# Four message-passing layers: keeping three DVE intermediates in PSUM between two DVE operations

## What was changed

Three intermediate results no longer go to SBUF. In phase_c the product L1507 is written back into its own bank BK[b], and the scan reads it from there; MS remains for elu in layer 0 alone. TensorE's project waits for the scan (ag) where it waited for the product (ms), since the bank is in use longer, and layer 0's wait for the transposes (tp) moves from the product to elu. In phase_relations z is written over the transposed sums in BK[2 + b]; the statistics, ACT's scaling and the multiplication by gamma read it there, and the multiplication writes HD in SBUF. TensorE's turn waits for that multiplication (zt) where it waited for z. In phase_last the scaled rows go to bank BK[5] (NEWP), beta is added there in place from its SBUF copy be3b, and only the last operation writes NEW in SBUF; the wait for the scatters moves to that operation, and the scaling waits for the previous chunk's last operation, as NEWP is one buffer. The copy of beta to PSUM is gone.

```diff
--- before.py
+++ after.py
@@ -1363,9 +1363,9 @@
         OLDW = F if l == 0 else F + 1
         OLD = [take(G * OLDW).rearrange("p (g f) -> p g f", f=OLDW) for _ in range(2)]
         NEW = [take(G * (F + 1)).rearrange("p (g f) -> p g f", f=F + 1) for _ in range(2)]
-        MS = [take(CH) for _ in range(2)]
         AG = [take(CH) for _ in range(2)]
         if l == 0:
+            MS = [take(CH) for _ in range(2)]
             ZM, ZE, ZR = ([take(CH) for _ in range(2)] for _ in range(3))
         assert a[0] <= 10240
         old_rows, new_rows = {0: (D0, T2), 1: (T2, T2)}[l]
@@ -1436,7 +1436,7 @@
                 def project(n, k):
                     b, q = half(n, k)
                     c = k * 4 + n
-                    at_least(te, ms, c - 1)
+                    at_least(te, ag, c - 1)
                     te.matmul(BK[b][:, :], weights[:, :], HT[:, bass.ds(c * CH, CH)], start=True, stop=True).then_inc(hp, 1)
 
                 def body(k, j):
@@ -1491,6 +1491,7 @@
                     c = k * 4 + n
                     dve.wait_ge(ze, c + 1)
                     dve.wait_ge(zr, c + 1)
+                    at_least(dve, tp, c - 1)
                     dve.scalar_tensor_tensor(MS[b], ZE[b], -1.0, ZR[b], ALU.add, ALU.add).then_inc(el, 1)
 
                 def body(k, j):
@@ -1502,9 +1503,7 @@
                     dve.wait_ge(hp, c + 1)
                     dve.wait_ge(ab_ld[b], q * 64 + 64)
 
-                    if l == 0:
-                        at_least(dve, tp, c - 1)
-                    dve.tensor_tensor(MS[b], BK[b][:, :], AB[b], ALU.mult).then_inc(ms, 1)
+                    dve.tensor_tensor(BK[b][:, :], BK[b][:, :], AB[b], ALU.mult).then_inc(ms, 1)
                     if ph is not None:
                         dense_dve_first(dve, ph, j, k)
                     dve.wait_ge(ms, c + 1)
@@ -1516,7 +1515,7 @@
                         at_least(dve, tp, c - 1)
                     if not first:
                         dve.wait_ge(ag, c)
-                    dve.tensor_tensor_scan(AG[b], CU[b], MS[b], 0.0 if first else AG[1 - b][:, CH - 1:CH],
+                    dve.tensor_tensor_scan(AG[b], CU[b], BK[b][:, :], 0.0 if first else AG[1 - b][:, CH - 1:CH],
                                            ALU.mult, ALU.add).then_inc(ag, 1)
                     if l == 0:
                         dve.wait_ge(ag, c + 1)
@@ -1592,6 +1591,7 @@
 
         TYS = [take(CH // 2, 1).bitcast(BF16) for _ in range(2)]
         TY = BK[4]
+        Z = [BK[2 + i][:, :].rearrange("p (g f) -> p g f", g=G) for i in range(2)]
         RS = [take(CH) for _ in range(2)]
         CU = [take(CH // 2).bitcast(BF16) for _ in range(2)]
         OLD = [take(G * (F + 1)).rearrange("p (g f) -> p g f", f=F + 1) for _ in range(2)]
@@ -1691,7 +1691,7 @@
                     b, q = half(n, k)
                     c = k * 4 + n
                     te.wait_ge(ag, c + 1)
-                    at_least(te, z, c - 1)
+                    at_least(te, zt, c - 1)
                     for g in range(G):
                         last = te.transpose(BK[2 + b][:, g * P:(g + 1) * P], AG[b][:, g * P:(g + 1) * P], ident[:, :])
                     last.then_inc(tp, 1)
@@ -1767,7 +1767,7 @@
                     c = k * 4 + n
                     act.wait_ge(nz, c + 1)
                     for g in range(G):
-                        last = act.activation(HD[b][:, g, :], HD[b][:, g, :], ACT.Identity, bias=NZ[:, g:g + 1], scale=RZ[:, g:g + 1])
+                        last = act.activation(Z[b][:, g, :], Z[b][:, g, :], ACT.Identity, bias=NZ[:, g:g + 1], scale=RZ[:, g:g + 1])
                     last.then_inc(vz, 1)
 
                 chunks(act, body)
@@ -1787,10 +1787,10 @@
                     c = k * 4 + n
                     dve.wait_ge(tp, c + 1)
                     dve.wait_ge(hd, c + 1)
-                    dve.tensor_tensor(HD[b], BK[2 + b][:, :].rearrange("p (g f) -> p g f", g=G), HD[b], ALU.add).then_inc(z, 1)
+                    dve.tensor_tensor(Z[b], Z[b], HD[b], ALU.add).then_inc(z, 1)
                     dve.wait_ge(z, c + 1)
                     for g in range(G):
-                        last = dve.bn_stats(BNZ[:, 0, g, :], HD[b][:, g, :])
+                        last = dve.bn_stats(BNZ[:, 0, g, :], Z[b][:, g, :])
                     last.then_inc(bz, 1)
                     dve.wait_ge(bz, c + 1)
                     for g in range(G):
@@ -1811,7 +1811,7 @@
                     b, q = half(n, k)
                     c = k * 4 + n
                     dve.wait_ge(vz, c + 1)
-                    dve.tensor_tensor(HD[b], HD[b], g2b[:, :].unsqueeze(1).broadcast_to([P, G, F]), ALU.mult).then_inc(zt, 1)
+                    dve.tensor_tensor(HD[b], Z[b], g2b[:, :].unsqueeze(1).broadcast_to([P, G, F]), ALU.mult).then_inc(zt, 1)
                     at_least(dve, new_st[b], q * 16)
                     dve.wait_ge(zt, c + 1)
                     dve.wait_ge(xb, c + 1)
@@ -1931,8 +1931,7 @@
             ("weights_loaded", "mask_loaded", "rows_loaded", "rows_scattered"))
         sb_ld = [sem(f"l_self_loaded{i}") for i in range(2)]
         sq, nb = sem("l_squares"), sem("l_plus_beta")
-        bp = sem("l_beta_in_psum")
-        BE = BK[4][:, 0:F]
+        NEWP = BK[5][:, :].rearrange("p (g f) -> p g f", g=G)
         (hd, xh, sm, gs, gd, mp, sp_, so, ag, qq, sd, rz, o, nw) = (sem(f"l_{n}") for n in
             ("h_dst", "x_plus_h", "both_summed", "s_weighted", "d_weighted", "messages", "self_message", "self_evacuated", "summed",
              "centred", "std", "rstd", "scaled", "rows_new"))
@@ -2087,10 +2086,10 @@
                     c = k * 4 + n
                     dve.wait_ge(sd, c + 1)
                     dve.reciprocal(RZ[:, 0:4], SD[:, 0:4]).then_inc(rz, 1)
-                    at_least(dve, sc[b], q * 64)
+                    at_least(dve, nw, c)
                     dve.wait_ge(rz, c + 1)
                     for g in range(G):
-                        last = dve.scalar_tensor_tensor(NEW[b][:, g, :], QL[b][:, g, :], RZ[:, g:g + 1],
+                        last = dve.scalar_tensor_tensor(NEWP[:, g, :], QL[b][:, g, :], RZ[:, g:g + 1],
                                                         g3c, ALU.mult, ALU.mult)
                     last.then_inc(o, 1)
 
@@ -2098,10 +2097,11 @@
                     b, q = half(n, k)
                     c = k * 4 + n
                     dve.wait_ge(o, c + 1)
-                    dve.tensor_tensor(NEW[b], NEW[b], BE.unsqueeze(1).broadcast_to([P, G, F]), ALU.add).then_inc(nb, 1)
+                    dve.tensor_tensor(NEWP, NEWP, be3b[:, :].unsqueeze(1).broadcast_to([P, G, F]), ALU.add).then_inc(nb, 1)
                     dve.wait_ge(nb, c + 1)
                     dve.wait_ge(xh, c + 1)
-                    dve.scalar_tensor_tensor(NEW[b], NEW[b], 0.0, OLD[b], ALU.max, ALU.add).then_inc(nw, 1)
+                    at_least(dve, sc[b], q * 64)
+                    dve.scalar_tensor_tensor(NEW[b], NEWP, 0.0, OLD[b], ALU.max, ALU.add).then_inc(nw, 1)
 
                 def body(k, j):
                     b, q = half(j, k)
@@ -2119,8 +2119,6 @@
                         scale(j - 2, k)
                         finish(j - 2, k)
 
-                dve.tensor_copy(BE, be3b[:, :]).then_inc(bp, 1)
-                dve.wait_ge(bp, 1)
                 chunks(dve, body)
                 scan(0, NCH // U)
                 for n in (-1, 0):
```

## What the kernel has to compute

```python
h = jnp.maximum(_layernorm(x, axis=-1), 0.0)
x = x + _L0_gnn_ref(h, ...)   # attention over 4 heads, softmax per destination, then elu
h = jnp.maximum(_layernorm(x, axis=-1), 0.0)
x = x + _L1_gnn_ref(h, ...)   # attention with edge features: segment_sum(w * h[src], dst)
h = jnp.maximum(_layernorm(x, axis=-1), 0.0)
x = x + _L2_gnn_ref(h, ...)   # 8 relations: out[dst] += W[type] h[src] + b; layernorm(out + h) * gamma + beta
h = jnp.maximum(_layernorm(x, axis=-1), 0.0)
x = x + _L3_gnn_ref(h, ...)   # attention with self loops; relu(layernorm(.) * gamma + beta) + h
```

## Baseline

| | |
|---|---|
| median of 3 runs | 4225.14 us (4215.37 to 4230.2) |
| the profiled execution | 4227.7 us |
| its span, first to last instruction | 4225.9 us |
| DVE busy over the span | 3257.6 us (77%), 11839 instructions |
| PE busy | 2903.4 us (69%) |
| POOL busy | 2582.3 us (61%) |
| ACT busy | 2284.6 us (54%) |

### One profiled run, no edit

How to read it: one execution, slowest core, us unless ns; L and a number is a source line. 1 busy time by engine, 2 the same in 40 slices (tenths; PEclk the granted TensorE clock), 3 DMA queues, 4 the chain that set the end, 5 groups by cost and what they waited for, 6 DMA issues and landing times. The chain is left out here.

```text
span 4225.9 us, 48162 instructions
## 1 busy us (share of the span) xinstructions
PE 2903.4 (69%) x8712; PEld 1379.6 (33%) x8712; DVE 3257.6 (77%) x11839; ACT 2284.6 (54%) x6945; POOL 2582.3 (61%) x2318
## 2 busy tenths in 40 slices
PE   1656652443988864666677777888888599378886
PEld 1222211111433322333344443333333333134443
DVE  3444436664899988999999998999999633589997
ACT  0222220212777764888788886777777655133333
POOL 2777751766655532555577775777767577157776
PEclk7888875565999985777666777999999799699998
DMA  3999973875444443656644454555555255289986
GB/s 81 268 275 274 276 218 116 191 188 141 138 134 136 132 132 101 182 179 179 178 143 146 142 149 117 153 151 154 153 152 151 85 162 160 80 288 304 294 301 208
DMA packets 742417, 741.12 MB, mean 175 GB/s; under 512 B 98065, under 2 KB 530610, under 8 KB 742116
## 3 DMA queue, kind: packets, MB, share of 16 engines
q1 hardware_dynamic: 698212, 650.88, 51.2%
q0 software_dynamic: 43904, 87.17, 8.4%
HBM read 486.78 MB, written 254.11 MB: 175 GB/s over the span
## 5 line engine op out<-in xcount | busy, mean ns | idle before, releaser
L712 PE MATMUL Q<-WW,U3T 128*128 128x256 f32 x1568 | 510.8, 482 | 0.0
L778 POOL DMA_INDIRECT ARENA<-T,IDX x392 | 395.6, 1009 | 126.3 <-issue 104.2
L609 POOL TENSOR_TENSOR X<-X,be2b 128x512 f32<-128x512 f32 x196 | 232.5, 1186 | 289.8 <-ACT UU L679 203.1
L712 PEld LDWEIGHTS Q<-WW,U3T 128*128 128x128 f32 x1568 | 355.2, 238 | 163.3 <-issue 106.6
L892 DVE TENSOR_TENSOR X<-X,c0b 128x512 f32<-128x512 f32 x196 | 136.1, 695 | 308.6 <-DMA X<-in_x_dram 307.0
L646 ACT ACTIVATE U<-X,SMnm,SMr 128x128 f32<-128x128 f32 x784 | 321.0, 482 | 69.7 <-DVE SMnm L534 69.7
L1545 POOL DMA_INDIRECT T<-ARENA,ENDN x196 | 211.1, 1077 | 206.1 <-DVE ARENA L1486 150.5
L1717 PE MATMUL BK<-ARENA,W2T 128*128 128x512 f32 x392 | 232.1, 700 | 129.1 <-DVE ARENA L1835 129.1
L657 ACT ACTIVATE UU<-UU,SMnm,SMr 128x128 f32<-128x128 f32 x596 | 245.1, 484 | 128.5 <-DVE SMnm L524 128.5
L2139 POOL DMA_INDIRECT out_dram<-ARENA,ENDO x196 | 243.1, 1240 | 110.0 <-DVE ARENA L2104 62.3
L906 DVE BATCH_NORM_STATS2 STS<-ARENA 128x6 f32<-128x128 f32 x784 | 169.3, 278 | 167.7 <-DMA ARENA<-T,IDX 167.7
(11 more groups left out here) (269 smaller groups left out, 8212.3 us busy)
## 6 DMA issues: line engine op xcount, KB each, us to landing
ARENA<-AL SPq DMA_DIRECT2D x296, 256.0 KB, 6.4
T<-X SPq DMA_DIRECT2D x196, 258.0 KB, 3.8
ARENA<-T SPq DMA_DIRECT2D x196, 258.0 KB, 3.8
X<-T SPq DMA_DIRECT2D x196, 258.0 KB, 3.8
T<-X SPq DMA_DIRECT2D x196, 256.0 KB, 3.3
X<-in_x_dram SPq DMA_DIRECT2D x195, 256.0 KB, 6.0
out_dram<-O SPq DMA_DIRECT2D x195, 256.0 KB, 3.0
T<-ARENA SPq DMA_DIRECT2D x98, 258.0 KB
```

What stands on the lines that cost most here:

```text
L609: pool.tensor_tensor(x, x, be2b[:, :].unsqueeze(1).broadcast_to([P, G, F]), ALU.add).then_inc(d_xb, 1)
L712: last = te.matmul(Q[:, g, :], U3T[s5 % 2][:, g * P:(g + 1) * P], WW3[:, :], start=False, stop=g % 2 == 1)
L778: pool.indirect_dma_start(out=SR[b][:, g, :], out_offset=None, in_=source, in_offset=bass.IndirectOffsetOnAxis(ap=index[:, c * G + g:c * G ...
```

## On the chip

Faster: a run takes 3.5% less time than it did.

The changed kernel takes 4075.06 us (median of 4 runs, 4054.19 to 4090.96) where the kernel before takes 4223.85: a ratio of 0.9646 with a 95% interval of 0.9599 to 0.9693. The forecast was 4088 in a range of 4050 to 4125. The profiled execution took 4076.11 us, 151.6 less than the profiled one of before.

The account below looks back on a forecast made before the run. DVE was taken to bound three stages, standing still during POOL additions when both its tensors lie in SBUF. Savings of 67 + 37 + 33 = 137 us, and 2.6 to the median, took 4227.7 to 4088 us; range 4050 to 4125.

Parts of the forecast that it names:

- 67 us forecast: phase_c(1, 1): scan 1.02 us shorter and L590 0.48 shorter, less 0.1, so 48 chunks x 1.40.
- the 0.1 a round given back to L524: phase_c(1, 1): POOL's L609 and L615 run until about when L524 comes, so 0.1 us a chunk was deducted.
- Rival (b): phase_c(1, 1) gains only the scan, 50 us in place of 67, kernel at 4105; chance 0.10.
- 37 forecast: Relation layer: L1814 falls to 0.69 us, L1818 still waits for L629, so 0.78 saved of 1.07; 47 x 0.78.
- up to some 0.5 us added or taken between L1825 and L524 is swallowed there: Relation layer: most of L524's 0.69 us is waiting for POOL's L1887, so such changes cost or gain nothing.
- the prediction's dear end: L1507, L1790, L2093 and L2101, writing PSUM: 0.55 us more each, a second pass of 512 columns; zero was taken.
- rival (e): L1507, L1790 and L2101 each take x more; at 1.1 us the gain is gone, at 1.65 kernel 4306; chance 0.04.
- (d): In-place PSUM operations run at half pace, 0.55 us more in L1507 and L2101; 54 us back, 4142; chance 0.05.
- 33 us and a round of 9.2 forecast: Last stage: L2104 falls from 1729 to about 690 ns, round from 9.89 to 9.2 us; 48 x 0.69.
- rival (a): Last stage: HDT loads land late and their wait replaces the one removed; stage gains nothing, kernel 4121; chance 0.13.
- two bounds: Last stage's round: 8.85 us for DVE alone and 9.89 as before the change.
- TensorE's 8.6 and DMA's share: Last stage: TensorE needs 8.6 us a round, and the DMA engines are busy 0.92 of the stage.

Follow-up runs that it names:

- e4: Kernel before, all tensors where they were, GpSimd's addition L629 in phase_c(1, 1) cut to one column: 4139.3 us, ratio 0.9829.
- e7: Changed kernel with two more bn_stats of 128 columns per relation-layer round, ahead of L1807: 4099.36 us, ratio 0.9734.
- e12: The changed kernel as it is, run again: 4086.31 us, ratio 0.9657 to the kernel before.
- e6: Changed kernel with the last stage's weight loads issued ahead of the load of the old rows: 4069.68 us, ratio 0.9675.
- e5: Changed kernel with the relation layer's L1814 also writing into PSUM, so L1818 reads one tensor there: 4051.3 us, ratio 0.9628.
- e8: Changed kernel with one more bn_stats over 512 columns behind the scan in phase_c(1, 1), moving L590 later: 4132.9 us, ratio 0.9822.
- e10b: Changed kernel with two more bn_stats of 128 columns per relation-layer round, behind L1807: 4077.98 us, ratio 0.9646.
- e11: e6 with GpSimd's addition L2148 in the last stage also cut to one column: 4057.74 us, ratio 0.9604 to the kernel before.

## Review

### Why the prediction came out as it did

**The mechanism** was the stated one: the held operations are free once one of their tensors lies in PSUM. e4 shows it from the other side, without PSUM.

**phase_c(1, 1)**: 67 us forecast, 71.2 measured. The scan and L590 gained what was written; the 0.1 a round given back to L524 was not needed, since L615 ends 4.78 us after the scan's start where the forecast had 4.85, 0.01 ahead of L524, which takes at most 153 ns in this stage. Rival (b) falls with it.

**phase_c(0, None)**: nothing was forecast, and nothing can be told from the spread of 278 to 294 us in which that stage lies with and without the edit.

**The relation layer**: 37 forecast, 35.4 measured, L1818 at 989 ns for a forecast of 1.0. One step failed, though it moved no time here: "up to some 0.5 us added or taken between L1825 and L524 is swallowed there". That stretch was read as DVE work ending in one wait, but L1807 lies in it, and its free passage hangs on 0.07 us. The trace of before had the row:

```profile
2911.93 0.19 DVE L1807 SCALAR_TENSOR_TENSOR ERT<-MVz,ERT 128x4 f32<-128x4 f32 x1
...
2912.05 1.28 POOL L615 TENSOR_TENSOR X<-X,U 128x512 f32<-128x512 f32 x1
...
L1807 DVE SCALAR_TENSOR_TENSOR ERT<-MVz,ERT x49: 164/183/942, 2613.5 to 3318.5; 128x4 f32<-128x4 f32 x49
```

It starts 0.12 ahead of L615, and its longest took 942 ns. Had the PSUM operands been as dear as the prediction's dear end (0.55 for L1790), the layer would by e7 (0.66 a round for 0.45 of work) have paid for them and more, instead of swallowing them; rival (e)'s allowance of 0.5 was wrong by as much. That the operations in PSUM cost 3 to 12 ns more is why it didn't show.

**PSUM's price**: zero taken, 3 to 12 ns found. The 0.065 us for a PSUM source, the estimate from the Trainium skill ("VectorE: DVE Perf Modes", section "The TRN2 errata"), are not seen: the scan from PSUM in phase_c(1, 1) takes 1267 ns, e4's scan from SBUF 1272. Rivals (d) and (e) fall.

**The last stage**: 33 us and a round of 9.2 forecast; 36.6 and 9.18 measured, and 40.2 in e12. By L2104, the line that the forecast counted from, the round went from 9.89 to (4059.5 - 3622.4) / 48 = 9.11. The waits for HDT are there as described, so rival (a) is partly in. But 9.2 was chosen between two bounds and not worked out, so that it came this close is in part luck. What the prediction did not see is GpSimd: with the waits gone, its additions hold L2114 (e6); it had named TensorE's 8.6 and DMA's share as the nearest limits.

**The sum**: 137 against 143.2 in the three stages. The further 7 us that bring the median to 4075 rather than 4082 (4225.1 - 143.2) are no part of the theory: without them the forecast of 4088 would have been 6 us off, and not 13.

### What to carry to other kernels

When a DVE line takes longer than its shape does elsewhere, lay GpSimd's timeline beside it: if both of its tensors lie in SBUF, it may be standing still for a GpSimd addition, and moving one of the tensors to PSUM, or the addition to another moment, frees it alike. Count the gain up to the end of that addition only, unless the operations behind it have a PSUM operand too (L1818, and e5). And before calling a stretch covered, look through it for small operations with two SBUF inputs: each stands still for a GpSimd addition that runs already, however few its columns.

### What the hardware showed that was not expected

Four columns are held like 512: L1807 takes 0.16 us or 0.98. GpSimd is held by DVE too: L615 takes 1710 ns where it runs into L590, 1262 where it doesn't. An extra 0.59 us of DVE work cost 1.48 us a round in e8, the same kind of work 0.66 for 0.45 in e7 and nothing in e10b; the price of an operation depended on what it pushed past the start of a GpSimd instruction. A DMA share of 0.98 over a stage was not full: e11 moved 340 GB/s where the changed kernel moved 326.
